# A vision block on one core: attention outputs on 128 partitions, one-hot matrices ahead of slot numbers, weights issued after the scores

### Which function is being tuned?

```python
h = patches @ W.T + b
h = h + ssm_layer(layernorm(h))
x = layernorm(h)
y = softmax(causal(q @ k.T / 4)) @ v          # per image, per head
x = x + y @ proj_w + proj_b
xn = layer_norm(x, ln2_w, ln2_b)
logits = xn @ w_g                             # top 2 of 8
# rank of each (choice, token) within its expert by a cumulative sum
xb = einsum('nec,nd->ecd', sec_mask, xn)      # the expert's tokens, 160 slots
out = gelu(xb @ fc_w + fc_b) @ pj_w + pj_b
x = x + einsum('nec,ecd->nd', cb_weight, out)
```

### What does the change do?

The outputs of the 12 heads go on 128 partitions, so that a group of two tiles has three blocks of 32 columns in place of four: one for the first 128 rows of each tile, and one that both tiles share, 64 rows each. The projection becomes one 128-row and one 64-row matmul for each tile. The residual of tiles 2 and 3 is added by an identity matmul into PSUM, statistics are taken from PSUM, and ScalarE copies these tiles to SBUF. The one-hot matrices of experts 0 and 1 are made before the slot numbers. The wait ahead of the DMAs of `pjb` and of the weights of experts 4 to 7 is for the scores, not for the attention outputs. Some counts of warm-up matmuls differ.

```diff
-PAIRS = HALF // PAIR
+PAIRS = P // PAIR
-WARM = dict(..., probabilities=1, spreading=2, slots=9,
-            attention_outputs=2, attention_norm=9)
+WARM = dict(..., probabilities=4, spreading=2, slots=4,
+            attention_norm=9)
...
-            sync.wait_ge(o_acc, U)
+            sync.wait_ge(s_acc, U + 1)
             sync.dma_start(pjb[:, 0:E, :], pj_b.partition_broadcast(P)).then_inc(in_pjb, 16)
...
@@ scalar
-                    nc.scalar.activation(o_half[:, u, i, :], bank[O_BANK[u][i]][0:HALF, 0:P], ACT.Copy,
-                                         scale=bmask[0:HALF, 0:1]).then_inc(o_ready, 1)
+                    nc.scalar.activation(o_half[:, u, i, :], bank[O_BANK[u][i]][:, 0:OK * PAIR], ACT.Copy,
+                                         scale=bmask[:, 0:1]).then_inc(o_ready, 1)
...
             nc.scalar.activation(gap[0:1, 0:1], zeros[0:1, 0:1], ACT.Sigmoid)
+            for t in range(UT, NT):
+                act.wait_ge(x1_acc, t + 1)
+                act.wait_ge(stats_ready, 2 * NT + t + 1)
+                nc.scalar.activation(x1[:, t, :], bank[X1_BANK[t]][:, 0:D], ACT.Copy).then_inc(x1_copied, 1)
...
@@ tensor, attend
-                        c, g = pair // PAIRS, pair % PAIRS
+                        k, g = (t % UT, pair) if pair < PAIRS else (UT, t % UT * 2 + pair - PAIRS)
...
@@ tensor, project_attention
                 for t in range(u * UT, (u + 1) * UT):
-                    for k in range(2):
-                        ins = mm(bank[X1_BANK[t]][:, 0:D], oT[:, 2 * t + k, :, :].rearrange("p i n -> p (i n)"), projw[:, k, :],
-                                 start=(k == 0), stop=(k == 1))
-                    ins.then_inc(x1_acc, 1)
+                    mm(bank[X1_BANK[t]][:, 0:D], oT[:, u * OK + t % UT, :, :].rearrange("p i n -> p (i n)"), projw[:, 0, :],
+                       start=(u == 0), stop=False, skip_group_check=True)
+                for t in range(u * UT, (u + 1) * UT):
+                    side = t % UT
+                    r = slice(side * LAST, (side + 1) * LAST)
+                    mm(bank[X1_BANK[t]][:, 0:D], oT[r, u * OK + UT, :, :].rearrange("p i n -> p (i n)"), projw[r, 1, :],
+                       start=False, stop=True, skip_group_check=True, tile_position=(side * LAST, 0)).then_inc(x1_acc, 1)
...
             project_attention(0)
-            keep_warm(bank[3], WARM["attention_outputs"])
+            pe.wait_ge(xpb_ready, 1)
+            for t in range(UT, NT):
+                mm(bank[X1_BANK[t]][:, 0:D], ident, xp[:, t, :], start=True, stop=False, skip_group_check=True)
             project_attention(1)
...
@@ vector, add_attention
                 dve.wait_ge(x1_acc, t + 1)
+                if t >= UT:
+                    return
                 V.tensor_tensor(x1[:, t, :], bank[X1_BANK[t]][:, 0:D], xp[:, t, :], ALU.add).then_inc(x1_ready, 1)
...
@@ vector, slots
-            V.tensor_reduce(rank[:], pos[:], AX_X, ALU.add)
             step(V.tensor_tensor(place[:], pos[:, 0:NT, :], pos[:, NT:J, :], ALU.add))
...
+            for e in range(2):
+                for t in range(NT):
+                    one_hot(e, t)
+            step(V.tensor_reduce(rank[:], pos[:], AX_X, ALU.add))
             V.tensor_tensor(first_row[:], rank[:], first_row[:], ALU.add)
             V.tensor_scalar(beyond[:], rank[:], float(CAP + 1), NOWHERE, ALU.is_ge, ALU.mult)
             step(V.scalar_tensor_tensor(rest_row[:], rank[:], float(P + 1), rest_row[:], ALU.is_ge, ALU.mult))
-            one_hot(0, 0)
             step(V.tensor_tensor(first_row[:], first_row[:], rest_row[:], ALU.add))
-            one_hot(0, 1)
             step(V.tensor_tensor(first_row[:], first_row[:], beyond[:], ALU.add))
-            one_hot(0, 2)
             V.tensor_tensor(to_row[:], first_row[:], cst[:, C_DUMP:C_DUMP + J], ALU.min).then_inc(to_row_ready, 1)
-            one_hot(0, 3)
-            for e in range(1, BY_MATMUL):
+            for e in range(2, BY_MATMUL):
                 for t in range(NT):
                     one_hot(e, t)
```

More of the change, by code:

```diff
@@ L106 @@
 HALVES = [(e, m) for m in range(2) for e in range(2)] + [(e, m) for e in range(2, E) for m in range(2)]
-WARM = dict(patches=8, norm=3, scan=2, ssm_norm=10, router=5, probabilities=1, spreading=2, slots=9,
-            attention_outputs=2, attention_norm=9)
+WARM = dict(patches=8, norm=3, scan=2, ssm_norm=10, router=5, probabilities=4, spreading=2, slots=4,
+            attention_norm=9)
 WARM_BETWEEN_GROUPS = (3, 0, 0)
@@ L201, in vit_block @@
         qkvw = sb("qkvw", [P, 2, 3 * D])
-        projw = sb("projw", [HALF, 2, D])
+        projw = sb("projw", [P, 2, D])
         gatew = sb("gatew", [HALF, 2, E])
@@ L247, in vit_block @@
         prob = xc[:, :, 0:UN]
-        o_half = tokw[0:HALF, :, :].rearrange("p k d -> p (k d)")[:, 0:2 * N].rearrange(
+        OK = UT + 1
+        o_half = tokw[:, :, :].rearrange("p k d -> p (k d)")[:, 0:U * IP * OK * PAIR].rearrange(
             "p (u i n) -> p u i n", u=U, i=IP)
-        oT = xT[:, :, :].rearrange("p c n -> p (c n)").rearrange("p (k i n) -> p k i n", k=2 * NT, i=IP)
+        oT = xT_all[:, :, :].rearrange("p c n -> p (c n)")[:, 0:U * OK * IP * PAIR].rearrange(
+            "p (k i n) -> p k i n", k=U * OK, i=IP)
         top = sb("top", [P, NT, 8])
@@ L337, in vit_block @@
         comb_ready, comb_acc, rest_acc, rest_ready = (sem(n) for n in ("comb_ready", "comb_acc", "rest_acc", "rest_ready"))
-        x1_ready, stats_ready = sem("x1_ready"), sem("stats_ready")
+        x1_ready, x1_copied, stats_ready = sem("x1_ready"), sem("x1_copied"), sem("stats_ready")
         var_ready, rstd_ready = sem("var_ready"), sem("rstd_ready")
@@ L833, in attend @@
                     for pair in range(HEADS // 2):
-                        c, g = pair // PAIRS, pair % PAIRS
+                        k, g = (t % UT, pair) if pair < PAIRS else (UT, t % UT * 2 + pair - PAIRS)
                         for i in range(IP):
                             r = slice(i * PAIR, (i + 1) * PAIR)
-                            ins = mm(bank[O_BANK[u][i]][g * PAIR:(g + 1) * PAIR, 0:2 * P].rearrange(
-                                         "p (h k n) -> p h k n", h=2, k=2 * UT)[:, :, t % UT * 2 + c, :],
+                            ins = mm(bank[O_BANK[u][i]][g * PAIR:(g + 1) * PAIR, 0:2 * OK * PAIR].rearrange(
+                                         "p (h k n) -> p h k n", h=2, k=OK)[:, :, k, :],
                                      v[r, t, pair * PAIR:(pair + 1) * PAIR],
@@ L1060, in statistics @@
                         added(t)
-                        ins = V.bn_stats(st[:, t, :], summed(t) if summed else src[:, t, :])
+                        of = summed(t) if summed else None
+                        ins = V.bn_stats(st[:, t, :], src[:, t, :] if of is None else of)
                         ins.then_inc(stats_ready, 1)
@@ L1077, in normalised @@
                     dve.wait_ge(rstd_ready, U * n + u + 1)
-                    if summed:
+                    if n == 1:
                         dve.wait_ge(copied, (u + 1) * UT)
+                    elif n == 2 and u == 1:
+                        dve.wait_ge(copied, UT)
                     for t in range(u * UT, (u + 1) * UT):
@@ L1188, in outputs_of_odd_heads @@
                     dve.wait_ge(o_ready, IP * u + i + 1)
[L1189 to L1192, removed]
+                    V.scalar_tensor_tensor(
+                        oT[:, u * OK:(u + 1) * OK, i, :],
+                        bank[O_BANK[u][i]][:, OK * PAIR:2 * OK * PAIR].rearrange("p (k n) -> p k n", k=OK), bmask[:, 1:2],
+                        o_half[:, u, i, :].rearrange("p (k n) -> p k n", k=OK), ALU.mult, ALU.add).then_inc(oT_ready, 1)
             shift(0)
@@ L1213, in add_attention @@
                 dve.wait_ge(x1_acc, t + 1)
+                if t >= UT:
+                    return
                 V.tensor_tensor(x1[:, t, :], bank[X1_BANK[t]][:, 0:D], xp[:, t, :], ALU.add).then_inc(x1_ready, 1)
                 dve.wait_ge(x1_ready, t + 1)
-            layer_norm(2, x1, add_attention, affine=(QP_L2W, QP_L2B))
+            layer_norm(2, x1, add_attention, lambda t: bank[X1_BANK[t]][:, 0:D] if t >= UT else None, x1_copied,
+                       (QP_L2W, QP_L2B))
             for u in range(U):
@@ L1434 @@
         "w_out": np.tile(np.repeat(a(L0_attn_W_out)[:S], S, axis=0), (2, 1)),
-        "qkv_w": np.stack([a(L0_ffn_attn_qkv_w)[0:P], np.concatenate([a(L0_ffn_attn_qkv_w)[P:D]] * 2)], axis=1),
-        "proj_w": halves(L0_ffn_attn_proj_w),
+        "qkv_w": by_partition(a(L0_ffn_attn_qkv_w)),
+        "proj_w": by_partition(a(L0_ffn_attn_proj_w)),
         "gate_w": halves(L0_ffn_w_g),
```

### What did one profiled run look like?

One profiled execution on the slowest core, in us unless ns is written; L12 is line 12 of the kernel. 1 busy time (PEld: TensorE's weight loads), 2 busy tenths in 40 slices (PEclk: granted clock), 3 DMA queues, 4 the chain that ended last, 5 costly groups with the idle time before them and its releaser, 6 DMA issues.

```text
span 125.0 us, 3112 instructions
## 1 busy us (share of the span) xinstructions
PE 116.0 (93%) x1286; PEld 92.4 (74%) x1291; DVE 62.4 (50%) x210; ACT 41.4 (33%) x105; POOL 26.1 (21%) x31
## 2 busy tenths in 40 slices
PE   6999589999999999588989999999999999999990
PEld 2799358656465787368446899989988898989780
DVE  2002947986863286849888710514701450461391
ACT  0040114763337922357035006413055005532000
POOL 0000220000399300000400777300062450030000
PEclk9999999999999999999999999999999999999999
DMA  3999889999960000007499999267001100007103
GB/s 82 311 353 324 263 266 350 393 422 482 424 225 3 5 5 5 0 5 252 100 383 423 416 394 356 104 169 136 5 31 63 39 31 31 0 31 197 60 0 126
DMA packets 11839, 22.71 MB, mean 182 GB/s; under 512 B 3089, under 2 KB 7874, under 8 KB 11794
## 3 DMA queue, kind: packets, MB, share of 16 engines
q1 hardware_dynamic: 9376, 19.40, 43.8%
q0 software_dynamic: 720, 1.75, 3.9%
q10 hardware_dynamic: 1730, 1.37, 3.8%
HBM read 19.58 MB, written 4.26 MB: 191 GB/s over the span
## 4 chain that ended last, share of the span: by engine, by line
PE 73%; DVE 18%; ACT 3%; issue 2%; POOL 1%; DVEq 0%
PE bank L982 13%; PE bank L962 8%; PE bank L600 6%; PE bank L633 5%; PE bank L967 5%; DVE conv L1125 4%; PE bank L987 3%; DVE st L1061 3%; PE bank L776 3%; PE bank L940 3%; PE bank L993 3%; PE bank L655 2%; PE bank L910 2%; PE bank L895 2%; DVE xT L1189 2%
## 5 line engine op out<-in xcount | busy, mean ns | idle before, releaser
L584 ACT ACTIVATE hid<-bank,ppt 128x160 f32<-128x160 f32 x48 | 14.4, 407 | 31.5 <-PE bank L967 22.9
L982 PE MATMUL bank<-pjw,hid 128*128 128x192 f32 x96 | 17.1, 329 | 0.0
L982 PEld LDWEIGHTS bank<-pjw,hid 128*128 128x128 f32 x96 | 15.4, 190 | 0.5 <-issue 0.5
L600 PE MATMUL bank<-zeros 128*128 128x512 bf16 x49 | 13.9, 420 | 1.5 <-DVE zeros L1101 1.2
L415 POOL TENSOR_TENSOR rstd<-ve,cst 128x2 f32<-128x2 f32 x6 | 4.4, 734 | 50.3 <-DVE ve L1074 33.2
L1314 DVE TENSOR_TENSOR conv<-bank,pjb 128x192 f32<-128x192 f32 x10 | 3.6, 357 | 19.1 <-PE bank L982 17.5
L450 POOL DMA_INDIRECT choice_out<-conv,put x7 | 6.7, 958 | 24.8 <-DVE conv L1314 12.6
L600 PEld LDWEIGHTS bank<-zeros 128*128 128x128 bf16 x54 | 5.2, 104 | 6.8 <-issue 2.1
L442 POOL DMA_INDIRECT slot_rows<-tokw,to_row x8 | 8.0, 998 | 9.3 <-DVE to_row L1261 7.2
L962 PE MATMUL bank<-ssm,fcw 128*128 128x160 f32 x60 | 9.2, 303 | 0.0
L962 PEld LDWEIGHTS bank<-ssm,fcw 128*128 128x128 f32 x60 | 8.4, 190 | 0.3 <-issue 0.3
(11 more groups left out here) (166 smaller groups left out, 192.2 us busy)
## 6 DMA issues: line engine op xcount, KB each, us to landing
fcw<-in_fc_w SPq DMA_DIRECT2D x8, 768.0 KB, 9.6
pjw<-in_pj_w SPq DMA_DIRECT2D x8, 576.0 KB, 10.7
pat<-in_patches SPq DMA_DIRECT2D x6, 256.0 KB, 4.7
slot_rows<-in_empty SPq DMA_DIRECT2D x1, 1300.0 KB, 16.4
pat<-slot_rows SPq DMA_DIRECT2D x7, 130.0 KB, 2.5
choice_out<-zeros SPq DMA_DIRECT2D x1, 768.0 KB, 17.6
pjb<-in_pj_b SPq DMA_DIRECT2D x1, 768.0 KB, 3.9
pat<-choice_out SPq DMA_DIRECT2D x4, 192.0 KB, 3.9
```

The lines of the kernel that those rows point to most:

```text
L584: nc.scalar.activation(hid[:, e % HB, f, :], bank[2 * (e % 2) + m][:, n * CAP:(n + 1) * CAP], ACT.Gelu, bias=ppt[:, PP_FCB + e * KF + f:PP ...
L600: mm(to[:], zeros_b[:, 0:P], zeros_b[:], start=True, stop=True)
L982: ins = mm(to[:, 0:D], hid[:, first_e % HB, f, 0:P], pjw[:, first_e, f, :], start=(f == 0), stop=(f == KF - 1))
```

### How fast was the old version?

| | us |
|---|---|
| median of 3 executions | 127.38 |
| lowest, highest | 126.55, 131.46 |
| the profiled execution, own time | 126.78 |
| its span in the trace | 125.0 |

### What was expected?

The kernel was taken as bound by a VectorE-TensorE chain where the change acts, then by TensorE alone. Attention 0.9 to 1.0 us and slots 0.4 us made 1.4 us off 127.4: 125.9 us, range 124.5 to 127.6.

### What happened to the run time?

New time over old: 0.992, so faster.

| | before | after |
|---|---|---|
| median | 126.61 us (16 executions) | 125.73 us (16 executions) |
| ratio, 95% interval | | 0.992 (0.990 to 0.995) |
| the profiled execution, own time | 126.78 us | 125.07 us |
| its span | 125.0 us | 123.3 us |

The account below looks back on a forecast made before the run.

Parts of the forecast that it names:

- the attention part: From attention outputs to second variance: narrower combinations save 0.2 us, two additions leaving VectorE's chain 0.7; sum 0.9 to 1.0 us.
- the slot part: Rank arithmetic to first hidden matmul: dispatch can begin 1.0 us sooner, but VectorE's work leaves a gain of 0.4 us.
- Earlier weights buy nothing: DMAs of output biases and the last four experts' weights start sooner: no gain, since TensorE waited for none.
- The read-back of rows just holds: Slot rows read back arrive no sooner, TensorE's transposes want them 1.4 us sooner; with some 2.5 us landing, slack holds.
- The way to a slower kernel: Five fewer warm-ups and a gap before hidden layer lower TensorE's clock; dispatch's 3.5 us double: 129.5 us; over 2% slower, 0.08.

Follow-up runs that it names:

- the slot part alone: The kernel before with four warm-up matmuls after the router, not nine, and one-hot matrices of experts 0 and 1 before slot numbers: 126.34 us, ratio 0.999.

### Why was the prediction nearly right in its time and wrong in its parts?

The forecast was 1.4 us less than before, 125.9 us, and most likely within 2%; measured were 125.73 us and 1.0 us less. That the absolute time was met is luck: the attention part was put 0.7 us too high and the slot part 0.2 us too low, and the kernel before was itself 0.8 us faster over 16 executions than over the first three. (The sums have slips of 0.1 us: 127.4 less 1.4 is 126.0 and not 125.9, and 125.9 with 3.5 us on top is 129.4 and not 129.5.)

**Main cause.** The kernel is 0.8% faster (ratio 0.992, 0.990 to 0.995) because the way from the rank arithmetic to the first hidden matmul fell from 5.23 to 4.61 us, and the way from the attention outputs to the second variance from 6.29 to 6.05. The first needed both halves of its edit: with the old order of one-hot matrices put back it took 5.24 us, with nine warm-up matmuls put back 5.16. These two make 0.86 us. A further 0.24 us at the very end of the trace is not shown to be the change's: in the trace before, VectorE waited 1.94 us for rows read back from DRAM and so was late with the last expert output, for which TensorE waited 0.28 us. And the granted clock may have a share in the measured 1.0 us, as told below.

**The attention part, forecast at 0.9 to 1.0 us, gave 0.24.** This is the step that failed. The prediction took 0.2 us off for narrower combinations of even and odd heads and 0.7 us for two additions that leave VectorE's chain. It counted nothing for the projections, since the overlap of their 64-row parts was to make up for the two identity matmuls. Both savings on VectorE came: the combinations took 1.97 us and not 2.15, and the way from the end of the first variance to that of the second, now without additions, 1.11 us (counted from the second pair of statistics) and not 1.81. The "nothing" was right as well, for the moment at which TensorE ends: its last projection was done 4.87 us after the first copy of even heads before, and 4.90 us after it now. What the prediction left out is that VectorE, once it is shorter, waits for just that moment. The statistics of tiles 2 and 3 now read the results of TensorE's last matmuls, and from there to the second variance it is 1.15 us; so the second pair starts 0.45 us later in the stretch than before, and 0.70 less 0.45 is what is left.

Two runs show that TensorE's row of matmuls sets this. With the two 64-row matmuls of tiles 0 and 1 left out, and VectorE's and ScalarE's work the same, the row ended at 4.18 us and the stretch took 5.33. With tiles 0 and 1 projected one after the other and no identity matmuls, VectorE's first addition came 0.32 us sooner, but the row ended at 4.97 us, and the stretch took 6.12. In both it was the same 1.15 us from the end of the row to the second variance. In the changed kernel VectorE, which had waited 0.64 us before its first addition, was free again only 0.03 us ahead of TensorE, so the two paths are nearly equal there.

**The slot part, forecast at 0.4 us, gave 0.62.** The mechanism was right: dispatch starts early (0.84 us after the start of the rank arithmetic and not 1.65), and then VectorE's own work is the limit. The size was off by a term that was missing. I took 0.1 us off for small steps that nothing fills any more, and they cost 0.11. But the last of the twelve one-hot matrices took 0.30 us and not 0.56, so that VectorE reached the scale-and-shift 4.12 us after the start of the rank arithmetic, not 4.27. That matrix took 0.56 us in both traces with the old order, where it ended 0.04 us after the end of the first scatter's instruction on GpSimd, and 0.30 us in all six with the new order, where it was over before that instruction started; no run moved the scatter alone, so the reason is not shown.

**Earlier weights buy nothing: borne out within what was measured.** With their wait put back the ratio was 0.992 again (0.987 to 0.997), and both stretches took what they take in the changed kernel.

**The read-back of rows just holds: true for the changed kernel, by luck of some tenths.** The prediction had the slot numbers leave about as late as before and the rows come in time for TensorE's transposes. The first was too kind: the slot numbers were ready 3.36 us after the start of the rank arithmetic and not 2.17, and the last scatter instruction took 1.55 us and not 0.96. Counted from the first hidden matmul, the reads left 2.1 us later than before. In the kernel with the slot part alone, where they left another 0.6 us later, TensorE lost 0.56 us at the first transposes, nearly all that the part had won. What makes the gap between last scatter and reads vary from 1.5 to 2.2 us from run to run is not settled.

**The way to a slower kernel**, a lower clock for dispatch, did not come: in the trace the granted clock was 1.00 (2.4 GHz) in each stretch of 2 us from 60 to 72, where TensorE's weight loads have two new waits for VectorE, 0.60 us ahead of dispatch and 0.39 us ahead of the hidden layer.

**The granted clock differs between the kernels, and its share in the gain is open.** All eight traces have a mean granted clock of 0.999 or 1.000, but not all executions do. Of 54 executions of the kernel before (44) and of the kernel with the slot part alone (10), only 11 had a mean of 0.995 or more; the others had 0.957 to 0.987. Of 57 executions of the changed kernel and its five variants, 50 had 0.995 or more. So it goes with the part that those six share, the attention part with its counts of warm-up matmuls, and not with the earlier weights, which one of the six lacks. In one comparison, six executions of the kernel before at 0.995 or more had a median of 126.31 us, its other 25 had 127.13. In another, at 0.995 or more, the changed kernel with the old wait ahead of the weights had a median of 125.59 us (7) and the kernel before 126.03 (3): 0.44 us, less than the 0.85 us that the two stretches say. Part of the measured 1.0 us may thus be clock that the kernel before loses. No kept trace has such a loss, and no run changed the warm-up counts alone, so neither its place nor its size is shown.

### What carries over to other kernels?

Work that is moved off a bounding engine goes somewhere: add up the receiving engine's whole row between two marks, in order, before the saving is counted. What the first engine saves ends where it has to wait for the last result of that row. Where two paths meet within a few tenths of a microsecond, an edit to either shows nothing alone, so try both together before one is dropped. And when a result that is needed later is pushed back "for free", write down how much slack its reader had and has.

### What did the hardware show that I had not expected?

In the five of eight traces where VectorE's addition of two 128x768 tiles in SBUF had started 0.21 to 0.24 us before the last scatter (78.42 and 78.66 in the changed kernel), GpSimd's instruction for that scatter took 1.54 to 1.57 us; those between the first and it took 0.96. In the other three the scatter had started first, and it took 0.96. The timeline of one of them, the changed kernel with nine warm-up matmuls:

```profile
79.14 0.96 POOL L446 DMA_INDIRECT slot_rows<-tokw,to_row  x1 [0.30 <-issue]
79.43 0.95 DVE L1344 TENSOR_TENSOR h<-h,x 128x768 f32<-128x768 f32 x1
```

The Trainium skill, page "SBUF — State Buffer", section Who interferes with whom, says that a VectorE instruction with two SBUF inputs contends with a GpSimd instruction that reads SBUF, and that who starts first holds the port; the 0.6 us here and the order of starts agree with that. No run moved that addition alone, so the link is read from eight traces and not tried.
